# Three search levels of the second diffusion step asked for one tile ahead: a graph network block on one core

## The chip, the cores and the metric

One core of a Trainium2 chip runs the whole program. The metric is device time in microseconds of one execution, median of 3.

## The reference

With N = 3327 nodes, 256 features and a sparse 0/1 matrix `adj`:

```python
h = relu(layernorm(x));  x = x + (adj != 0) @ (h @ W + b) / deg[:, None]
X = relu(layernorm(x));  S = adj + eye
Rf, Rb = S / rowsum(S), S / colsum(S)[:, None]
Xf = Xb = Xa = X;  Z = 0
for s in range(2):
    logits = (Xa @ W1) @ W2 @ (Xa @ W3).T
    A = softmax over the smallest set of largest entries of each row that holds 0.9 of its softmax
    Xf, Xb, Xa = Rf @ Xf, Rb @ Xb, A @ Xa
    Z += Xf @ U1[s] + Xb @ U2[s] + Xa @ U3[s]
x = x + layernorm(X + Z) * gamma + beta
```

The change concerns the line that makes `A` in the second pass (s = 1): finding, for each of 3327 rows, the threshold above which the kept probabilities add up to 0.9.

## The kernel before

The rows are cut into 26 tiles of 128 (the last partly filled). `diffusion_step(s)` is called twice. In it every engine runs its own `body(i)` for i from -2 to 27 in order, and the engines meet only at semaphores. Roles of the indices within `body(i)`: k = i-1 is the tile whose product is being made, i the one whose search ends on DVE and whose graph sums PE makes, j = i+1 the one whose levels are being searched, m = i+2 the one that has just received its logits. The probabilities of a tile live in one of three buffers `pb`.

What happens to a tile in the second step (the lines are those of the profile):

- PE makes its logits in four pieces (L1299) into the same two PSUM pairs that the transposes of another tile's probabilities use. DVE copies them to `pb` piece by piece (`take_logits`, L1188) and takes the negated maximum. ACT takes the exponential (`exponentials`, L874).
- The threshold is then narrowed in six *levels*, three rough ones on a quarter of the row (832 columns) and three fine ones on the whole row (3327). Each level is a pair of passes of ACT over the probabilities (`sums`): n = 2e is the Relu sum of level e (L892), n = 2e+1 the Sign sum (L897). POOL turns the two sums into the next trial threshold (`level(j, e)`, L808 to L822: four or five dependent instructions on 128x1 operands), and ACT's next Relu waits for that. `goal` (L794, L795) makes two constants of the tile before level 0. The first tile has three levels only.
- When all six are in (`p_ready`, L825), DVE's `search(i)` brackets the threshold (L1019 on), verifies one point by a pass over the row (L1043), makes the part of the row below the cut (L1052), finds the largest entries in 16 segments (L1057), takes the logits of tile i+2, sorts 40 candidates (L1062, L1064), and ends with 16 replacements (L1116) and one subtraction over the whole row, L1119. After L1119 the tile's probabilities are masked.
- PE transposes the masked probabilities in four chunks (L1326), ACT copies each chunk to SBUF (L916, called the pt copy below), PE multiplies it with `xa` (L1334). The two chunks in flight share two PSUM pairs with the logits, so the order on PE is: transposes of chunks 0 and 1, product 0, transposes 2, product 1, transposes 3, logits piece 0, product 2, logits piece 1, product 3, logits 2 and 3. Logits piece 0 also needs the pt copy of chunk 2.
- PE makes the graph sums of tile i (L1380). ACT copies these in four pieces, two for each of `n = 0, 1` (L963, L965, called the sx copies). POOL adds them up (`spread`, L781), adds the tile's contribution to y (`add_z`, L787), and adds the identity to the adjacency tile (L838). ACT also copies the product (`xo_sb`, L934) and two transposed operands (`zt`, L942 and L945), and `z_sb` (L924).

Nothing plans this order. It is what the body functions say, in each engine's own queue. For ACT the list `STEPS[c]` says which sums of tile j follow the pt copy of chunk c (c = 0 to 3), which follow the `xo_sb` copy (`STEPS[4]`) and which the `zt` copies (`STEPS[5]`). For POOL, `EARLY` is the first level that `body(i)` treats for tile j, the levels below it being treated for tile m one body earlier.

Of the kernel before, what the change touches and what calls it, by code (L numbers as in the profile page):

```python
# [44 lines left out]
def gnn_program(nc, x, adj, W, b, W1, W2, W3, U1, U2, U3, gamma, beta, out):  # L45
# [7 lines left out]
    T = -(-N // P)  # L53
# [17 lines left out]
    ROUGH = (0, 3)  # L71
    BISECTIONS = (4, 3)
    ACT_BISECTIONS = (3, 3)
    EARLY_BISECTIONS = (0, 1)
    AIM = (6.0, 16.0)
    CUT_AIM = (6.0, 24.0)
    VERIFIED = (0, 1)
# [595 lines left out]
    def diffusion_step(s):  # L673
        first = s == 0
        AB, EARLY, SUB = ACT_BISECTIONS[s], EARLY_BISECTIONS[s], ROUGH[s]
        G, R = SEGMENTS[s], SORTED[s]
# [4 lines left out]
        def S2(name):  # L681
            return sem2(f"step_{name}")
# [4 lines left out]
        def step_sweep(eng, body):  # L687
            for i in range(-2, T + 2):
                body(Idx(0, i, s * T, 6))
# [13 lines left out]
        with nc.Block() as block:  # L703
# [66 lines left out]
            @block.gpsimd  # L770
            def _(pool):
                if first:
                    for v in pb:
                        nc.gpsimd.memset(v[:, N:NP], 0.0).then_inc(S("p_pad"), 1)

                def spread(i):

                    pool.wait_ge(S2("sx_lo")[i.slot], sums_copied(i))
                    after(pool, "fbT_psum", i + -1)
                    for n, dst in enumerate((xf_sb, xb_sb)):  # L780
                        nc.gpsimd.tensor_tensor(dst[i.slot][:, :], t_hi[:, n, :], t256[i.slot][:, n, :], ALU.add).then_inc(S2("xfb")[i.slot], 1)  # L781

                def add_z(k):

                    pool.wait_ge(S("z_copy"), k.t + 1)
                    pool.wait_ge(S2("y_loaded")[k.slot], 16 * (k.use_here + 1))
                    nc.gpsimd.tensor_tensor(y_sb[k.slot][:, :], z_sb, y_sb[k.slot][:, :], ALU.add).then_inc(S("y_sum"), 1)  # L787

                def goal(j):

                    u = j.third
                    pool.wait_ge(S("exp"), j.n + 1)
                    share = nucleus_pad[:, :] if j.t == T - 1 else NUCLEUS
                    nc.gpsimd.tensor_scalar(targets[u][:, :], mass[u][:, 0:1], share, None, ALU.mult)  # L794
                    ch.link(nc.gpsimd.tensor_scalar(over[u][:, 5:6], mass[u][:, 0:1], (NUCLEUS - 1.0) * WSUB / N, None, ALU.mult))  # L795

                def level(j, e):

                    if not j.inside(T) or e >= LEVELS[s][j.t]:
                        return  # L800
                    u, last, f = j.third, e == LEVELS[s][j.t] - 1, e - SUB
                    if e == 0:
                        goal(j)
                    o, g = over[u], f + 1
                    t = rough_t[u][:, e:e + 1] if f < 0 else thr[u][:, 2 + f:3 + f]
                    up, down = math.exp(MOVES[s][e]), math.exp(-MOVES[s][e])
                    pool.wait_ge(S3("sums")[u], levels_before(s, j.t) + e + 1)
                    ch.link(nc.gpsimd.tensor_scalar(o[:, 2:3], o[:, 1:2], float(WSUB if f < 0 else N), t, ALU.add, ALU.mult))  # L808
                    if f < 0:
                        m, enough = o[:, 3:4], o[:, 5:6]  # L810
                        ch.link(nc.gpsimd.tensor_scalar(m, o[:, 2:3], -0.5, o[:, 0:1], ALU.mult, ALU.add))  # L811
                    else:
                        m, enough = mass[u][:, 2 + f:3 + f], targets[u][:, :]
                        ch.link(nc.gpsimd.tensor_scalar(m, o[:, 2:3], 0.5, o[:, 0:1], ALU.mult, ALU.add))  # L814
                    if g < BISECTIONS[s]:
                        ch.link(nc.gpsimd.tensor_scalar(o[:, 4:5], m, enough, up - down, ALU.is_ge, ALU.mult))  # L816
                        if g < 0:
                            ch.link(nc.gpsimd.tensor_scalar(rough_t[u][:, e + 1:e + 2], o[:, 4:5], down, t, ALU.add, ALU.mult))  # L818
                        else:
                            ch.link(nc.gpsimd.tensor_scalar(thr[u][:, 2 + g:3 + g], o[:, 4:5], down, t, ALU.add, ALU.mult))  # L820
                            if not last:
                                ch.link(nc.gpsimd.tensor_scalar(minus_t[u][:, g:g + 1], thr[u][:, 2 + g:3 + g], -1.0, None, ALU.mult))  # L822
                    pool.sem_inc(S3("point")[u], 1)  # L823
                    if last:
                        pool.sem_inc(S("p_ready"), 1)  # L825

                pool.wait_ge(S("search_consts"), 1)
                ch = Chain(pool, f"step_levels_{s}")

                def body(i):  # L830
                    j, k, m = i + 1, i + -1, i + 2
                    if not first and k.inside(T):
                        spread(k)
                    if not first and (i + -2).inside(T):
                        add_z(i + -2)
                    if i.inside(T):
                        pool.wait_ge(S2("at_loaded")[i.slot], 16 * (i.use + 1))
                        nc.gpsimd.tensor_tensor(at[i.slot][:, i.t, :], at[i.slot][:, i.t, :], ident16[:, :], ALU.add)\  # L838
                            .then_inc(S2("st_ready")[i.slot], 1)
                    for e in range(EARLY, SUB + ACT_BISECTIONS[s]):  # L840
                        level(j, e)
                    if not first:
                        level(m, 0)
                    if first and k.inside(T):
                        pool.wait_ge(S2("xfb")[k.slot], 2 * (k.use + 1))
                        pool.wait_ge(S2("fb_stored")[1 - k.slot], 16 * (k + 1).use)
                        ch.add(nc.gpsimd.tensor_copy(fb_sb[:, 0:D], xf_sb[k.slot][:, :]))
                        ch.link(nc.gpsimd.tensor_scalar(xk_sb[:, :], xb_sb[k.slot][:, :], kappa[:, :], None, ALU.mult))
                        ch.link(nc.gpsimd.tensor_copy(fb_sb[:, 2 * D:3 * D], xk_sb[:, :]))
                        nc.gpsimd.tensor_tensor(fb_sb[:, D:2 * D], xf_sb[k.slot][:, :], fb_sb[:, 0:D], ALU.subtract)\  # L850
                            .then_inc(S2("fb_lo")[k.slot], 1)
                        nc.gpsimd.tensor_tensor(fb_sb[:, 3 * D:4 * D], xk_sb[:, :], fb_sb[:, 2 * D:3 * D], ALU.subtract)\
                            .then_inc(S2("fb_lo")[k.slot], 1)
                step_sweep(pool, body)
                if not first:
                    pool.wait_ge(sem("scale_in"), 32)
                    pool.wait_ge(sem("x1_in"), 16)
                    for t in range(T):
                        nc.gpsimd.tensor_tensor(x1_in[:, t, :], x1_in[:, t, :], beta_bc, ALU.add).then_inc(sem("x1_beta"), 1)

            @block.scalar
            def _(act):
                act.wait_ge(S("search_consts"), 1)

                STEPS = ((), (0,), (1,), (2, 3), (4,), (5,)) if first else ((), (2, 3), (4, 5), (6, 7), (8, 9, 10), (11,))
                relus = Chain(act, "step_relu_sum", base=sum(sum(LEVELS[q]) for q in range(s)))
                signs = {}

# [32 lines left out]
                def body(i):  # L901
                    j, k, m = i + 1, i + -1, i + 2
# [51 lines left out]
                    if i.inside(T):  # L954
                        act.wait_ge(S("sx_psum"), i.n + 1)
                        if first:
                            for n, sc in enumerate((rinv, cinv)):
                                nc.scalar.activation(t256[i.slot][:, n, :], bank[5][:, D:2 * D], ACT.Copy, scale=sc[:, i.t, :])\
                                    .then_inc(S2("sx_lo")[i.slot], 1)
                        else:  # L960
                            act.wait_ge(S2("xfb")[1 - i.slot], 2 * (i + 1).use)
                            for n, sc in enumerate((rinv_s, cinv_r)):
                                nc.scalar.activation(t_hi[:, n, :], bank[5 + n][:, 0:D], ACT.Copy, scale=sc[:, i.t, :])\  # L963
                                    .then_inc(S2("sx_lo")[i.slot], 1)
                                nc.scalar.activation(t256[i.slot][:, n, :], bank[5 + n][:, D:2 * D], ACT.Copy, scale=sc[:, i.t, :])\  # L965
                                    .then_inc(S2("sx_lo")[i.slot], 1)
                    if not first and i.static and i.t == T - 1:
                        layernorm_sqrt(act, 2, 0, T - 2)
                step_sweep(act, body)
# [452 lines left out]
```

## Time and profile before

| | us |
|---|---|
| median of 3 runs | 2429.49 (2428.2 to 2429.57) |
| the profiled execution, its own time | 2429.49 |
| its span in the profile | 2427.7 |
| busy: PE, DVE, ACT, POOL | 1973.3, 1950.0, 1702.9, 824.5 |

The span is that of the instructions; the execution's own time is 1.8 us longer. The second diffusion step takes a little under half of the span, from about 1.22 ms on. Two engines are busy for some 80% of it, so no single busy figure tells what sets the time, and the waits have to be read.

### The profile page before, as it was taken

The numbers are of one execution on the slowest core, as the hardware profiler recorded it, in microseconds if no ns is written. First come the engines' busy times: TensorE is split into PE (matmuls) and PEld (weight loads), VectorE is DVE, ScalarE is ACT, GpSimd is POOL, SyncE is SP. The second block draws the span as 40 slices with busy tenths as digits, with TensorE's granted clock in tenths as the row PEclk, the third lists the DMA queues.
The fourth block names the chain that finished last, engine by engine and source line by source line (L and its number), as shares of the span: only waits on it lengthen the run. The fifth ranks groups of instructions, "written<-read, shape, count | busy, mean of one in ns | idle before, by whom it ended". The sixth has DMA issues, their size and how long they took to land. (4 is left out here: it accounts for less than half of the span.)

```text
span 2427.7 us, 33017 instructions
## 1 busy us (share of the span) xinstructions
PE 1973.3 (81%) x10002; PEld 1293.6 (53%) x10002; DVE 1950.0 (80%) x6082; ACT 1702.9 (70%) x1806; POOL 824.5 (34%) x1438
## 2 busy tenths in 40 slices
PE   2999664999999999998928887888878878788783
PEld 1555322666666666666615555555555555555552
DVE  6777657888888888888468888888888888888875
ACT  4444137888888888888348778787787877877740
POOL 2000042444444444444332433334333342332413
PEclk9999876999999999999968999999999989999996
DMA  6777220011111111111060010010100101001023
GB/s 232 278 284 283 85 100 32 27 50 50 50 50 50 50 50 50 50 47 48 26 219 18 20 40 20 23 38 20 40 21 20 40 20 40 21 20 40 19 70 122
DMA packets 65726, 167.62 MB, mean 69 GB/s; under 512 B 7037, under 2 KB 45307, under 8 KB 61947
## 3 DMA queue, kind: packets, MB, share of 16 engines
q1 hardware_dynamic: 65530, 165.43, 19.6%
q8 instruction: 72, 1.18, 0.2%
q14 instruction: 124, 1.02, 0.1%
HBM read 117.95 MB, written 47.45 MB: 68 GB/s over the span
## 5 line engine op out<-in xcount | busy, mean ns | idle before, releaser
L1334 PE MATMUL banks<-xa,pt 128*128 128x256 f32 x2704 | 686.4, 409 | 149.4 <-ACT pt L916 149.4
L1334 PEld LDWEIGHTS banks<-xa,pt 128*128 128x128 f32 x2704 | 535.6, 204 | 306.2 <-ACT pt L916 161.4
L892 ACT ACTIVATE junk_a<-pb_all,minus_t 128x3327 f16<-128x3327 f32 x151 | 463.9, 3072 | 226.9 <-POOLq L823 226.5
L897 ACT ACTIVATE junk_a<-pb_all,minus_t 128x3327 f16<-128x3327 f32 x151 | 463.3, 3068 | 2.6
L1380 PE MATMUL banks<-region,at 128*128 128x512 f16 x2028 | 451.3, 382 | 0.0
L808 POOL TENSOR_SCALAR over<-over,points 128x1 f32<-128x1 f32 x151 | 108.0, 715 | 920.0 <-ACT junk_a L897 919.9
L1380 PEld LDWEIGHTS banks<-region,at 128*128 128x128 f16 x2028 | 199.7, 99 | 231.9 <-issue 7.1
L1188 DVE TENSOR_SCALAR_CACHE_REDUCE pb_all<-banks 128x1024 f32<-128x1024 f32 x260 | 210.9, 849 | 111.5 <-PE banks L1299 108.7
L1299 PE MATMUL banks<-keys,qs 64*128 64x512 f32 (+1 forms) x832 | 201.3, 580 | 87.7 <-DVE pb_all L1188 47.7
L916 ACT ACTIVATE pt<-banks 128x896 f32<-128x896 f32 x208 | 173.5, 865 | 111.8 <-PE banks L1326 111.8
L1057 DVE MAX8 junk_v<-below 128x8 f32<-128x208 f32 (+1 forms) x624 | 222.4, 432 | 2.2
L1052 DVE SCALAR_TENSOR_TENSOR below<-pb_all,cur 128x3327 f32<-128x3327 f32 x52 | 203.1, 3906 | 1.9
L1388 PE MATMUL banks<-u_sb,zt 128*128 128x256 f32 x624 | 157.7, 405 | 42.4 <-ACT zt L945 42.4
L1326 PE MATMUL banks<-ident,pb_all 128*128 128x128 f32 x1352 | 180.1, 279 | 13.0 <-issue 6.6
L1326 PEld LDWEIGHTS banks<-ident,pb_all 128*128 128x128 f32 x1352 | 157.8, 144 | 26.6 <-issue 14.5
L874 ACT ACTIVATE pb_all<-pb_all,negmax 128x3327 f32<-128x3327 f32 x52 | 159.2, 3062 | 12.8 <-DVE negmax L1193 12.8
L1299 PEld LDWEIGHTS banks<-keys,qs 64*128 64x128 f32 x832 | 69.7, 193 | 174.0 <-DVE pb_all L1188 69.0
L1005 DVE SCALAR_TENSOR_TENSOR below<-pb_all,points 128x3327 f32<-128x3327 f32 x31 | 114.2, 3685 | 51.9 <-POOLq L825 51.8
L1388 PEld LDWEIGHTS banks<-u_sb,zt 128*128 128x128 f32 x624 | 120.0, 199 | 61.2 <-ACT zt L942 44.6
L533 PE MATMUL banks<-region,at 128*128 128x512 f16 x676 | 151.5, 381 | 0.0
L1116 DVE MATCH_REPLACE8 below<-junk_v,below 128x208 f32<-128x208 f32 x416 | 143.5, 359 | 0.0
L892 ACT ACTIVATE junk_a<-pb_all,rough_t 128x832 f16<-128x832 f32 x78 | 77.6, 995 | 48.6 <-POOLq L823 47.6
(222 smaller groups left out, 2928.3 us busy)
## 6 DMA issues: line engine op xcount, KB each, us to landing
at<-adjT_d SPq DMA_DIRECT2D x52, 832.0 KB, 4.9
region<-in_adj_dram SPq DMA_DIRECT2D x25, 1663.5 KB, 8.0
adjT_d<-at SPq DMA_DIRECT2D x26, 832.0 KB, 3.9
fb_d<-fb_sb SPq DMA_DIRECT2D x26, 256.0 KB, 2.0
region<-fb_d SPq DMA_DIRECT2D x2, 3328.0 KB, 18.7
y_d<-y_sb SPq DMA_DIRECT2D x50, 128.0 KB, 1.9
x_d<-pb_all SPq DMA_DIRECT2D x1, 3328.0 KB, 10.4
qs<-q_d SPq DMA_DIRECT2D x104, 32.0 KB, 4.1
```

The source lines that it names most:

```text
L874: nc.scalar.activation(p, p, ACT.Exp, bias=negmax[u][:, :], accum_out=mass[u][:, 0:1]).then_inc(S("exp"), 1)
L892: nc.scalar.activation(junk_a[:, 0:w], pb[u][:, 0:w], ACT.Relu, scale=sign, bias=t, accum_out=over[u][:, 0:1])\
L897: nc.scalar.activation(junk_a[:, 0:w], pb[u][:, 0:w], ACT.Sign, scale=sign, bias=t, accum_out=over[u][:, 1:2])\
L916: nc.scalar.activation(pt[sl][:, 0:n * P], pt_ps[sl][:, 0:n * P], ACT.Copy).then_inc(S2("pt")[sl], 1)
L1052: ch.link(nc.vector.scalar_tensor_tensor(out=below[:, 0:N], in0=p, scalar=cut, in1=p, op0=ALU.is_lt, op1=ALU.mult, accum_out=below_sum[:, :]))
L1057: ch.add(nc.vector.max(cand[:, 8 * g:8 * g + 8], below[:, g * W8:(g + 1) * W8]))
L1188: nc.vector.tensor_scalar(halves_of_p[:, h:h + n, a:a + w], halves_of_bank[:, h:h + n, 0:w], 1.0, -3.0e38, ALU.mult, ALU.max, accum_out=mi ...
L1299: nc.tensor.matmul(pt_ps[c % 2][:, h * CW:h * CW + w], qs[j.slot][r, :], keys[r, s * HW + c0:s * HW + c0 + w], start=True, stop=True).then ...
L1326: last = nc.tensor.transpose(pt_ps[sl][:, t * P:(t + 1) * P], p[:, (t0 + t) * P:(t0 + t + 1) * P], ident[:, :])
L1334: last = nc.tensor.matmul(bank[4][:, 0:D], pt[sl][:, t * P:(t + 1) * P], xa[:, t0 + t, :], start=(t0 + t == 0), stop=(t0 + t == T - 1))
L1380: last = nc.tensor.matmul(bank[5 + n][:, :], at[i.slot][:, t, :], mov, start=(t == 0), stop=(t == T - 1))
L1388: last = nc.tensor.matmul(bank[7][:, 0:D], zt[:, q, :], u_sb[:, q // KD, q % KD, :], start=(q == 0), stop=(q == 5))
```

## The change

In the second step three levels instead of one are treated a body earlier. POOL gets `level(m, 1)` and `level(m, 2)` behind `level(m, 0)` at the end of its body, and no longer treats these levels for j in the next one. ACT issues the sums of level 1 of tile m between the sx copies of n = 0 and n = 1, and those of level 2 behind the sx copies of n = 1. The remaining sums, those of levels 3 to 5, are spread anew over the gaps of the next body. No instruction is added or removed, and the first step is as before.

```diff
-    EARLY_BISECTIONS = (0, 1)
+    EARLY_BISECTIONS = (0, 3)
...
                     if not first:
                         level(m, 0)
...
+                    if not first:
+                        level(m, 1)
+                        level(m, 2)
...
-                STEPS = ((), (0,), (1,), (2, 3), (4,), (5,)) if first else ((), (2, 3), (4, 5), (6, 7), (8, 9, 10), (11,))
+                STEPS = ((), (0,), (1,), (2, 3), (4,), (5,)) if first else ((), (6,), (7,), (8, 9), (10,), (11,))
...
                             for n, sc in enumerate((rinv_s, cinv_r)):
...
                                 nc.scalar.activation(t256[i.slot][:, n, :], bank[5 + n][:, D:2 * D], ACT.Copy, scale=sc[:, i.t, :])\
                                     .then_inc(S2("sx_lo")[i.slot], 1)
+                                if n == 0 and m.inside(T):
+                                    for q in range(2, 4):
+                                        sums(m, q)
+                    elif not first and m.inside(T):
+                        for q in range(2, 4):
+                            sums(m, q)
+                    if not first and m.inside(T):
+                        for n in range(4, 6):
+                            sums(m, n)
```

## Rows read from the trace of the kernel before

**Rows 1.** Instructions of lines L1119 and L874 from 1270 to 2300 us, durations in ns.

```profile
L1119 DVE TENSOR_TENSOR pb_all<-pb_all,below x24: 3619/3620/3621, 1285.3 to 2284.5; 128x3327 f32<-128x3327 f32 x24
L874 ACT ACTIVATE pb_all<-pb_all,negmax x24: 3053/3062/3067, 1287.6 to 2288.4; 128x3327 f32<-128x3327 f32 x24
```

**Rows 2.** Waits from 1288 to 2288 us: who for whom, total, times, longest.

```profile
ACT junk_a L892 <- POOLq L823: 136.8, 94, 2.1
...
PE banks L1334 <- ACT pt L916: 114.3, 23, 5.8
```

**Rows 3.** Timeline of DVE, one tile: start, duration, instruction, idle before and releaser.

```profile
1806.47 3.62 DVE L1119 TENSOR_TENSOR pb_all<-pb_all,below 128x3327 f32<-128x3327 f32 x1
...
1812.97 3.68 DVE L1043 SCALAR_TENSOR_TENSOR below<-pb_all,cur 128x3327 f32<-128x3327 f32 x1
...
1818.46 4.23 DVE L1052 SCALAR_TENSOR_TENSOR below<-pb_all,cur 128x3327 f32<-128x3327 f32 x1
...
1836.75 1.23 DVE L1188 TENSOR_SCALAR_CACHE_REDUCE pb_all<-banks 128x1024 f32<-128x1024 f32 x1 [0.84 <-PE banks L1299]
...
1850.37 3.62 DVE L1119 TENSOR_TENSOR pb_all<-pb_all,below 128x3327 f32<-128x3327 f32 x1
```

**Rows 4.** Timeline of POOL, the same tile.

```profile
1809.77 0.45 POOL L808 TENSOR_SCALAR over<-over,points 128x1 f32<-128x1 f32 x1 [7.14 <-ACT junk_a L897]
...
1813.08 3.64 POOL L795 TENSOR_SCALAR over<-points 128x1 f32<-128x1 f32 x1
...
1819.16 4.11 POOL L781 TENSOR_TENSOR xb_sb<-fb_sb,t 128x256 f32<-128x256 f32 x1
...
1824.33 0.26 POOL L808 TENSOR_SCALAR over<-over,rough_t 128x1 f32<-128x1 f32 x1
...
1828.08 0.27 POOL L808 TENSOR_SCALAR over<-over,rough_t 128x1 f32<-128x1 f32 x1 [2.37 <-ACT junk_a L897]
```

**Rows 5.** Timeline of ACT, the same tile.

```profile
1809.57 3.06 ACT L874 ACTIVATE pb_all<-pb_all,negmax 128x3327 f32<-128x3327 f32 x1
...
1813.87 0.99 ACT L897 ACTIVATE junk_a<-pb_all,rough_t 128x832 f16<-128x832 f32 x1
...
1816.28 1.73 ACT L916 ACTIVATE pt<-banks 128x896 f32<-128x896 f32 x2
...
1824.30 0.92 ACT L916 ACTIVATE pt<-banks 128x896 f32<-128x896 f32 x1 [3.80 <-PE banks L1326]
1825.79 0.99 ACT L892 ACTIVATE junk_a<-pb_all,rough_t 128x832 f16<-128x832 f32 x1 [0.57 <-POOLq L823]
...
1826.90 0.99 ACT L897 ACTIVATE junk_a<-pb_all,rough_t 128x832 f16<-128x832 f32 x1
...
1829.86 3.07 ACT L892 ACTIVATE junk_a<-pb_all,minus_t 128x3327 f16<-128x3327 f32 x1 [1.28 <-POOLq L823]
...
1833.05 3.07 ACT L897 ACTIVATE junk_a<-pb_all,minus_t 128x3327 f16<-128x3327 f32 x1
...
1838.10 3.07 ACT L892 ACTIVATE junk_a<-pb_all,minus_t 128x3327 f16<-128x3327 f32 x1 [1.52 <-POOLq L823]
...
1846.33 3.07 ACT L892 ACTIVATE junk_a<-pb_all,minus_t 128x3327 f16<-128x3327 f32 x1 [1.88 <-POOLq L823]
...
1853.19 3.07 ACT L874 ACTIVATE pb_all<-pb_all,negmax 128x3327 f32<-128x3327 f32 x1
```

**Rows 6.** Timeline of PE, the same tile, and the first product of the next.

```profile
1817.26 6.24 PE L1334 MATMUL banks<-xa,pt 128*128 128x256 f32 x14 [5.35 <-ACT pt L916]
1823.33 0.93 PE L1326 MATMUL banks<-ident,pb_all 128*128 128x128 f32 x7
...
1827.76 1.13 PE L1299 MATMUL banks<-keys,qs 64*128 64x512 f32 x4
...
1860.89 4.92 PE L1334 MATMUL banks<-xa,pt 128*128 128x256 f32 x14 [5.08 <-ACT pt L916]
```

**Rows 7.** One stretch: length, busy of PE, PEld, DVE, ACT, POOL; granted clock; DMA.

```profile
1817.30:1823.30 6.00, 6.00 (x14) 4.73 (x15) 5.77 (x11) 3.15 (x6) 5.55 (x6) 0.50 0.00 1
```

## Prediction

> **What bounds the kernel now.** I read the page first: PE and DVE are each busy for about 80% of the span, ACT for 70%. None of them is full, so I looked at the second step as a repeating pattern. The instructions of L1119, which end each tile's search, stand 24 times between 1285.3 and 2284.5 us [rows 1]: 999.2 us for 23 tiles, 43.45 us each. Then the waits: ACT stands 136.8 us for POOL's threshold updates, and PE stands 114.3 us for ACT's pt copy [rows 2]. Last I laid one tile of the four engines side by side [rows 3 to 6]. The reader should see a ring and not one full engine: ACT sums, POOL updates, ACT sums again, and at the same time DVE masks, PE transposes, ACT copies, PE multiplies and makes logits, DVE takes them.
>
> The second thing to see is that POOL stands still while DVE runs one of its three long passes. L795 normally takes 0.2 to 0.3 us like its neighbours, but here it starts 0.11 us after L1043 and ends at 1816.72, 0.07 after L1043 ends at 1816.65. The second L781 starts during L1052 and ends at 1823.27, after L1052's end at 1822.69. L808 at 1809.77 lasts 0.45 instead of 0.27 and ends 0.13 after L1119 does at 1810.09 [rows 3, 4]. POOL's updates beside DVE's many short instructions are not stretched (L808 at 1824.33 takes 0.26). So I take each long pass of DVE as a gate that is closed to POOL.
>
> **A frame for one tile.** Let M be the end of L1119. In the tile of the rows M is 1810.09. First pt copy: M+6.19. First piece of logits on PE: 11.48 after that copy. Third take of DVE (1836.75): 8.99 after the logits start. Next M (1853.99): 17.24 after the take. Sum 43.90 [rows 3, 5, 6]. The last three terms are chains inside PE and DVE, which the change doesn't touch, if ACT has chunks 2 and 3 copied in time. What it touches is the first term: how long after M the first pt copy starts.
>
> **The change part by part.** It adds and removes no instruction, and no DMA is moved. ACT's four rough passes (levels 1 and 2, 0.99 us each, 4.2 us in all with their spacing) go from behind the pt copies to in front of them. ACT runs in order, so the first pt copy now waits for these four passes and for two updates of POOL between them. Before, both updates were covered: under the first by the pt copies and PE's first product (ACT's wait of 3.80 at 1824.30 is for PE), the second nearly so (1.28 us of wait) [rows 5].
>
> Prices of one link [rows 4, 5]: Relu to Sign of a rough level 1.11 (1825.79 to 1826.90); Sign start to POOL's first instruction 1.18 (1826.90 to 1828.08); an update of four instructions, from its start to the next Relu, 1.46 (1824.33 to 1825.79), so 1.20 behind its first instruction's end; one of five 1.78 (1828.08 to 1829.86), or 1.51 behind it; ACT free for the next thing 0.99 after a rough Sign starts.
>
> Now where the gates stand: L1119 holds M-3.62 to M, L1043 M+2.88 to M+6.56, L1052 M+8.37 to M+12.05 or M+12.6 (3.68 long, or 4.23 as in the row) [rows 3]. In the row the search began as soon after M as DVE gets there, with the levels already in, so the changed kernel can't start it sooner.
>
> I have to assume where M stands against the exponential (E), and check it at the end. Level 0 of tile m reaches POOL at E+5.48 (Sign at E+4.30, plus 1.18) [rows 5]. Assume that this falls under L1119, that is, E is some 5.5 to 9.1 us ahead of M (up to 10.5 one of the four instructions still falls under it). Then:
> - level 0: the first instruction ends M+0.13, Relu of level 1 at M+1.33, Sign M+2.44, POOL reached M+3.62: L1043 has the gate since M+2.88. The first instruction ends M+6.69.
> - level 1: Relu of level 2 at M+7.89, Sign M+9.00, first pt copy M+9.99. POOL reached at M+10.18, under L1052.
> - level 2: ends there M+12.2 to 12.7, Relu of level 3 M+13.7 to 14.2, over at M+16.9 to 17.4. It stands in ACT's order ahead of the copy of chunk 2, which PE's order makes ready at M+17.5. So that copy is not late.
>
> So the first pt copy comes at M+9.99 and not at M+6.19. The next term, copy to logits, depends on TensorE's clock: the first product took 6.24 us in the row, 4.92 in the next tile [rows 6], and the profile shows a granted clock of 0.50, the lower level of 1.2 GHz, through the first [rows 7], after 5.35 us in which PE had stood. In the changed kernel PE stands about 9.2 us there (its first transposes end near M+1.8, the product starts M+10.97). I take 11.0 us for the term, the middle of 10.2 (with 4.92) and 11.5 (with 6.24). If the low clock should last through the next product of 3.2 us too, up to 12.5 or 13.
>
> Sum: 9.99 + 11.0 + 8.99 + 17.24 = 47.2 us per tile, 3.8 more than 43.45. With 10.2 for the second term it is 46.4, with 12.5 48.7.
>
> **Check of the assumption.** From the first pt copy ACT has to do: the copy of chunk 2, which PE makes ready (8.02 after the first copy in the row, 1824.30, with the 11.5 term; 7.54 with 11.0), the Sign of level 3 0.82 later at 8.36, then Sign to Relu of level 4 5.05, Relu 4 to Relu 5 8.23, Relu 5 to the next exponential 6.86 [rows 5]. E comes 28.5 after the copy, M 11.0 + 8.99 + 17.24 = 37.2 after it. So M stands 8.7 us behind E, whatever it was one tile earlier, and E+5.48 is M-3.2: under L1119, which began at M-3.62. In the kernel before, M is near E+0.5 (1810.09 against 1809.57). The pattern therefore moves within one tile to where three updates in a row meet three closed gates.
>
> The Trainium skill, page "SBUF — State Buffer", section "Who interferes with whom", has it that VectorE and GpSimd share a pair of ports, which an instruction of VectorE with two inputs in SBUF holds whole against a GpSimd instruction that reads SBUF, until it ends; the trace agrees (L795: 3.64 us). By a sharing of bandwidth instead the three updates would be only somewhat slower, and the sum would be near the faster rival below.
>
> **What is hidden or given back.** ACT loses its 3.80 wait for PE and two short waits, which is worth nothing while DVE and PE set the ring. POOL's `spread`, which shared the gate with L1052 (4.23 instead of 3.68), now comes after level 2, near M+14: DVE gets about 0.55 back, but then it waits for logits, which come at M+21 where it is ready near M+18. `spread` has time until PE needs it behind product 3, near M+30. The sx copies of n = 1 come later by 2 to 3 us; PE's next graph sums are most of a tile away. `add_z` and the identity are as little urgent. Cost 0 for each; without this cover 0.7 to 1.5 us per tile.
>
> **Ends of the step.** The first tile of the pattern starts from M = E+1.26 (1285.3 plus 3.62, against 1287.6) [rows 1]. There level 0 is caught by L1043 and level 1 by L1052, the first pt copy comes at E+16.7, the next M 37.2 later at E+53.9, and this interval is 52.7. At the end of the step the last search starts about 1.8 later against the last M, since ACT reaches its `xo_sb` copy later. Total: 52.7 + 22 x 47.2 + 1.8 = 1092.9 against 999.2, so +94 us. The profiled execution's own time (2429.49; its span is 2427.7) is the median of the runs too, so the forecast is 2523 us, 3.9% slower. Its own range follows from 46.4 and 48.7: 2429.5 + 75 to + 127, 2505 to 2556; I cut the top to 2548, since in the tile of the rows the transposes behind the first product were back at a normal 0.93 us.
>
> **Rivals.**
> - *Faster: level 0 gets past L1119.* If POOL's update of level 0 is not held by that subtraction (the row shows only the last 0.3 us of such an overlap), Relu 1 comes at E+6.94 = M-1.7, and Relu 2 at M+2.1, ahead of L1043. Then Sign 2 is at M+3.2, the pt copy at M+4.2, and a tile takes 4.2 + 11.0 + 8.99 + 17.24 = 41.4: with the same long first interval 52.7 + 22 x 41.4 + 1.8 = 965, 34 us less, 2395 us. It decides at M = E+10.5 with the gate, or at any M without it. For: the margin is 1.8 us. Against: L808 ends 0.13 behind L1119 [rows 3, 4]. Chance 0.12.
> - *Alternation.* If low clock through two products pushes M beyond E+10.5, level 0 slips past, the next tile takes 3.4 + 11.0 + 8.99 + 17.24 = 40.6, PE stands shorter, and M falls back. Tiles of 40.6 and about 48 in turn give 44.4 on the mean, +20 to +30 us, 2455. Chance 0.09.
> - *No change.* ACT's order turns out to be all covered, because DVE already waits for the logits (0.84 us before the third take) and the ring takes up the delay. For that the pt copy would have to stand within 0.4 us of M+6.2. Chance 0.04.
> - The forecast, every tile caught: 0.75.
>
> A measurement of this kernel tells about 0.2% (5 us) from no change. Faster 0.12, within 0.2% 0.04, slower 0.84. The range that holds 8 in 10 takes the forecast's own and reaches down to the alternation: 2450 to 2548.
>
> **What would show it.** In the profile after: L1119 every 46.4 to 48 us; the wait of PE's L1334 for the pt copy at 8 to 9.5 us per tile (now 5.0); POOL's first instruction of levels 0 (L808), 1 and 2 each stretched over 1 us and ending 0.1 behind L1119, L1043 and L1052; L1052 down to 3.68; `spread` not stretched; M 8 to 9 us behind E; DVE waiting 3 to 5 us for the first piece of logits. I would be wrong if a level-0 update is found unstretched while L1119 runs, if M stands elsewhere against E, or if the copy of chunk 2 is late behind Relu 3.

## The result

The changed kernel takes 2497.4 us (2494.7 to 2497.9) against 2429.5: ratio 1.028, interval 1.026 to 1.030. It is 2.8% slower; the forecast was 3.9% slower, 2523 us. The profiled execution took 2493.0 us with a span of 2491.2, so 63.5 us more than the span before.

The first view is the two lines that repeat once per tile, the subtraction that ends the search (now L1131) and the exponential (now L877), with the count and first and last start. They answer to [rows 1].

```profile
L1131 DVE TENSOR_TENSOR pb_all<-pb_all,below x24: 3619/3620/3620, 1282.6 to 2349.8; 128x3327 f32<-128x3327 f32 x24
L877 ACT ACTIVATE pb_all<-pb_all,negmax x24: 3052/3061/3065, 1284.9 to 2344.7; 128x3327 f32<-128x3327 f32 x24
```

Between the first and the 24th subtraction there are 1067.2 us instead of 999.2: 68.0 more. The pattern starts 2.7 us earlier than before, and what follows it is some 1.8 us shorter, which gives the 63.5. So the time was lost in the repeating part of the second step and nowhere else. The profiled execution is 4.4 us quicker than the median of the runs; no trace shows where those 4.4 us lie.

These are the waits from 1288 to 2308 us, that is over 22 tiles; [rows 2] has those of 23 tiles before:

```profile
ACT junk_a L895 <- POOLq L823: 246.9, 110, 4.1
DVE pb_all L1200 <- PE banks L1311: 198.4, 66, 11.3
...
PE banks L1346 <- ACT pt L919: 187.0, 22, 13.1
```

ACT's wait for POOL's updates rose from 136.8 to 246.9 us, PE's wait for the pt copy from 114.3 us (5.0 for each of 23 tiles) to 187.0 us (8.5 for each of 22). ACT did no more work than before; it stands in another place.

One tile of the changed kernel. DVE's timeline first, with its three long passes (L1131, L1055, L1064) and the next subtraction; compare [rows 3]:

```profile
1889.04 3.62 DVE L1131 TENSOR_TENSOR pb_all<-pb_all,below 128x3327 f32<-128x3327 f32 x1
...
1892.59 0.23 DVE L1031 TENSOR_SCALAR least<-points,target 128x5 f32<-128x5 f32 x1
...
1894.83 3.68 DVE L1055 SCALAR_TENSOR_TENSOR below<-pb_all,cur 128x3327 f32<-128x3327 f32 x1
...
1900.31 3.68 DVE L1064 SCALAR_TENSOR_TENSOR below<-pb_all,cur 128x3327 f32<-128x3327 f32 x1
...
1913.25 1.23 DVE L1200 TENSOR_SCALAR_CACHE_REDUCE pb_all<-banks 128x1024 f32<-128x1024 f32 x1 [4.38 <-PE banks L1311]
...
1920.94 1.22 DVE L1200 TENSOR_SCALAR_CACHE_REDUCE pb_all<-banks 128x1024 f32<-128x1024 f32 x1 [0.84 <-PE banks L1311]
...
1934.56 3.62 DVE L1131 TENSOR_TENSOR pb_all<-pb_all,below 128x3327 f32<-128x3327 f32 x1
```

POOL in the same tile; compare [rows 4]. The three L808 are the first instructions of the updates of levels 0, 1 and 2:

```profile
1889.45 3.34 POOL L808 TENSOR_SCALAR over<-over,rough_t 128x1 f32<-128x1 f32 x1 [1.84 <-ACT junk_a L900]
...
1896.34 2.31 POOL L808 TENSOR_SCALAR over<-over,rough_t 128x1 f32<-128x1 f32 x1 [2.37 <-ACT junk_a L900]
...
1902.13 2.00 POOL L808 TENSOR_SCALAR over<-over,rough_t 128x1 f32<-128x1 f32 x1 [2.37 <-ACT junk_a L900]
...
1906.48 0.73 POOL L781 TENSOR_TENSOR xb_sb<-fb_sb,t 128x256 f32<-128x256 f32 x1
```

An instruction that takes 0.27 us takes 3.34, 2.31 and 2.00 us. They end at 1892.79, 1898.65 and 1904.13; the three passes end at 1892.66, 1898.51 and 1903.99. Each ends 0.13 to 0.14 us behind the pass it fell under. From the second tile of the pattern on all tiles do so, with 3.0 to 3.35, 2.31 and 1.99 to 2.00 us. The addition of L781, which took 4.11 us before, takes 0.73 again: the changed kernel traded its place under the pass for that of a level update.

ACT and PE, to be read against [rows 5, 6]:

```profile
1901.94 1.70 ACT L919 ACTIVATE pt<-banks 128x896 f32<-128x896 f32 x2
...
1905.63 3.07 ACT L895 ACTIVATE junk_a<-pb_all,minus_t 128x3327 f16<-128x3327 f32 x1 [1.71 <-POOLq L823]
...
1908.69 0.90 ACT L919 ACTIVATE pt<-banks 128x896 f32<-128x896 f32 x1
```

```profile
1902.89 4.80 PE L1346 MATMUL banks<-xa,pt 128*128 128x256 f32 x14 [8.41 <-ACT pt L919]
...
1911.95 1.13 PE L1311 MATMUL banks<-keys,qs 64*128 64x512 f32 x4
```

With M at 1892.66 the first pt copy comes at M+9.28 (forecast 9.99, before 6.19), the logits 10.01 behind it, the third take 8.99 after them, the next M 17.24 after that. The sum is 45.5 us for this tile and 46.6 for the next, and so on in turn, 46.1 on the mean.

The same four terms, as means over the 22 tiles that follow the first interval, say where the loss is. A tile takes 46.11 us instead of 43.48. The first term, M to the first pt copy, went from 6.57 to 9.28 us. Copy to logits was 10.68 and is 10.60. The third and fourth terms, 8.99 and 17.24 us, are the same in both kernels. So the first term carries the whole loss, and the slower clock of the first product, which both kernels have, carries none of it.

### The profile page after: what moved, and what is told of

Read it like the earlier page. It is cut to its first block, busy times and chain, and to the rows that moved or that the text cites. A ratio compares the mean times of both kernels' runs of the same rounds, so it can differ in the third digit from the quotient of the medians.

```text
span 2491.2 us, 33017 instructions
## 1 busy us (share of the span) xinstructions
PE 1956.3 (79%) x10002; PEld 1286.8 (52%) x10002; DVE 1924.2 (77%) x6082; ACT 1700.4 (68%) x1806; POOL 838.4 (34%) x1438
## 4 chain that ended last, share of the span: by engine, by line
ACT 21%; issue 13%; POOL 13%; PE 4%; DVE 1%; POOLq 0%; DMA 0%; ACTq 0%; DVEq 0%; SPq 0%
ACT junk_a L900 10%; ACT junk_a L895 8%; POOL over L808 7%; PE banks L1346 3%; POOL over L816 1%; ACT pt L919 1%; POOL over L811 1%; POOL rough_t L818 1%; POOL points L820 1%; DVE region L1274 1%; POOL minus_t L822 1%; POOL points L814 1%; DVE region L1269 0%; ACT zt L945 0%; PE banks L1338 0%
## 5 line engine op out<-in xcount | busy, mean ns | idle before, releaser
L808 POOL TENSOR_SCALAR over<-over,points 128x1 f32<-128x1 f32 x151 | 104.5, 692 | 881.3 <-ACT junk_a L900 881.2
L808 POOL TENSOR_SCALAR over<-over,rough_t 128x1 f32<-128x1 f32 x78 | 185.1, 2373 | 169.2 <-ACT junk_a L900 169.1
L1338 PE MATMUL banks<-ident,pb_all 128*128 128x128 f32 x1352 | 181.6, 281 | 54.5 <-DVE pb_all L1131 34.4
L1338 PEld LDWEIGHTS banks<-ident,pb_all 128*128 128x128 f32 x1352 | 159.1, 145 | 68.0 <-issue 56.5
L1064 DVE SCALAR_TENSOR_TENSOR below<-pb_all,cur 128x3327 f32<-128x3327 f32 x52 | 191.6, 3684 | 1.9
L877 ACT ACTIVATE pb_all<-pb_all,negmax 128x3327 f32<-128x3327 f32 x52 | 159.3, 3063 | 12.9 <-DVE negmax L1205 12.9
L1400 PE MATMUL banks<-u_sb,zt 128*128 128x256 f32 x624 | 148.5, 388 | 1.1 <-ACT zt L948 1.1
```

Source lines behind the costliest of these rows:

```text
L877: nc.scalar.activation(p, p, ACT.Exp, bias=negmax[u][:, :], accum_out=mass[u][:, 0:1]).then_inc(S("exp"), 1)
L1064: ch.link(nc.vector.scalar_tensor_tensor(out=below[:, 0:N], in0=p, scalar=cut, in1=p, op0=ALU.is_lt, op1=ALU.mult, accum_out=below_sum[:, :]))
L1338: last = nc.tensor.transpose(pt_ps[sl][:, t * P:(t + 1) * P], p[:, (t0 + t) * P:(t0 + t + 1) * P], ident[:, :])
```

## Experiments

All were timed in three rounds beside the kernel before, which had a median of 2428.2 us beside the first four and of 2426.4 beside the last three. The times per tile below are those between the first and last of 24 exponentials.

**POOL's half alone.** The kernel before, with the two `level` calls and `EARLY_BISECTIONS = (0, 3)` (not shown), and nothing else:

```diff
                     if not first:
                         level(m, 0)
+                        level(m, 1)
+                        level(m, 2)
```

> The kernel before with only POOL's half of the change: levels 1 and 2 of tile m are treated at the end of POOL's body, ahead of spread, add_z and the identity. ACT's order is as before. If the loss is ACT's order, this is no slower than before: level 1 no longer waits behind spread, 0 to 0.6 us less per tile, 2415 to 2431 us. Rival, that spread and add_z coming later hold PE or DVE up: 2440 us or more.

Measured: 2409.5 us, ratio 0.992 (0.991 to 0.994), 42.7 us per tile. `spread` and `add_z` come later and nobody misses them; level 1 no longer stands behind them. So the loss appears only with ACT's half. The gain, 19 us, is more than the range I expected. POOL's updates are held in this kernel too: in the tile of 1843 us the first instructions of levels 0 and 1 take 2.63 and 1.98 us. But in ACT's order the first pt copies stand ahead of the sums that wait for these updates, and the first term is 5.54 us on the mean. Being held by a pass of DVE costs only what stands behind it in ACT's order.

**One level alone.** Level 1's passes between the sx copies and its update at the end of POOL's body, level 2 and the rest where they were in the kernel before. Against the changed kernel:

```diff
-    EARLY_BISECTIONS = (0, 3)
+    EARLY_BISECTIONS = (0, 2)
...
-                        level(m, 2)
...
-                STEPS = ((), (0,), (1,), (2, 3), (4,), (5,)) if first else ((), (6,), (7,), (8, 9), (10,), (11,))
+                STEPS = ((), (0,), (1,), (2, 3), (4,), (5,)) if first else ((), (), (4, 5), (6, 7), (8, 9, 10), (11,))
...
-                    if not first and m.inside(T):
-                        for n in range(4, 6):
-                            sums(m, n)
```

> The change for level 1 alone: its two passes between the sx copies, its update at the end of POOL's body; level 2 and all later sums stay where they were in the kernel before. Theory of the gates, walked through as in the prediction: the mask ends about 1 us behind the exponential, level 0 then waits for the verifying pass, the first pt copy comes at E+11.7, the rest of ACT's chain takes 35.8: about 47 us per tile, as slow as the whole change or slower, 2495 to 2530 us. Rival, cost in proportion to the passes set in front of the pt copy: half of the loss, 2455 to 2470 us.

Measured: 2530.6 us, ratio 1.042 (1.040 to 1.044), 47.7 us per tile, at the upper end of the expected range. Half of the passes moved, and it costs half as much again as moving all of them. Cost in proportion to the passes is out. The first pt copy stands at M+10.75 on the mean, the other terms are 10.8, 8.99 and 17.24 us. The timeline of POOL in this kernel shows why one level is enough: the exponential is at 1858.10 and the mask at 1859.56, only 1.5 us apart as the expectation had it, and levels 0 and 1 fall under the verifying and the cutting pass (L1051 to 1866.16, L1060 to 1871.64).

```profile
1863.66 2.63 POOL L808 TENSOR_SCALAR over<-over,rough_t 128x1 f32<-128x1 f32 x1 [1.83 <-ACT junk_a L899]
...
1869.79 1.98 POOL L808 TENSOR_SCALAR over<-over,rough_t 128x1 f32<-128x1 f32 x1 [2.37 <-ACT junk_a L899]
```

**Long passes in four pieces,** in the changed kernel and in the kernel before:

```diff
-                        ch.add(nc.vector.tensor_tensor(p, p, below[:, 0:N], ALU.subtract))
+                        for c0, c1 in PIECES:
+                            ch.add(nc.vector.tensor_tensor(p[:, c0:c1], p[:, c0:c1], below[:, c0:c1], ALU.subtract))
```

and the same for the verifying and the cutting pass, with their four partial sums added up.

> The changed kernel, with DVE's three long passes of each tile of the second step (verify, cut, subtraction) cut into four pieces each of about 0.9 us, so that an update of POOL has to wait for a piece and not for a pass. DVE's work is the same apart from 9 more instruction starts and two small sums per tile. Theory of the closed gates: the three updates of levels 0 to 2 come through with at most 0.9 us of delay each instead of 2 to 3.4, the first pt copy moves from 17.9 us behind the exponential to 12.8 to 14.5, a tile takes 41 to 43 us instead of 46.1, and the kernel needs 2385 to 2430 us. Rival, that the cost is only the four passes of ACT and two updates set in front of the pt copy: nothing changes but DVE's added starts, 2495 to 2510 us.

> The kernel before, with the same three passes in four pieces. In it the updates behind DVE's passes are covered by PE's first product, except that level 1 comes about 0.6 us late. Theory of the gates: 0 to 0.7 us less per tile, 2413 to 2432 us; the gates cost the kernel before next to nothing because other work stands there. Rival, that POOL's waits are a cost of DVE's passes wherever they stand: the kernel before gains as much as the changed one does.

Measured: the changed kernel in pieces 2499.2 us (ratio to before 1.029, 1.027 to 1.031), no better than without; the kernel before in pieces 2411.2 (0.993, 0.992 to 0.995), 17 us better, a little below the expected range. By the letter of what I had written the first result speaks for the rival. POOL's timeline in that kernel says otherwise. These are the four instructions of the update of level 1:

```profile
1896.84 1.12 POOL L810 TENSOR_SCALAR over<-over,rough_t 128x1 f32<-128x1 f32 x1 [2.38 <-ACT junk_a L902]
1898.05 0.91 POOL L813 TENSOR_SCALAR over<-over 128x1 f32<-128x1 f32 x1
1899.07 0.93 POOL L818 TENSOR_SCALAR over<-over 128x1 f32<-128x1 f32 x1
1900.09 0.27 POOL L820 TENSOR_SCALAR rough_t<-over,rough_t 128x1 f32<-128x1 f32 x1
```

And these are the second, third and fourth piece of DVE's verifying pass:

```profile
1896.74 1.08 DVE L1057 SCALAR_TENSOR_TENSOR below<-pb_all,cur 128x832 f32<-128x832 f32 x1
...
1897.75 1.08 DVE L1057 SCALAR_TENSOR_TENSOR below<-pb_all,cur 128x832 f32<-128x832 f32 x1
...
1898.76 1.08 DVE L1057 SCALAR_TENSOR_TENSOR below<-pb_all,cur 128x832 f32<-128x832 f32 x1
```

Each of POOL's first three instructions ends 0.13 to 0.16 us behind one piece, and the next one, which depends on it, finds the next piece already running. From the start of the first to the end of the fourth the update takes 3.5 us here and 3.4 us in the changed kernel without pieces (1896.34 to 1899.76). The first pt copy comes at M+8.96 on the mean, only 0.3 us sooner than at M+9.28, and the search is 0.2 us longer for the added instructions. The experiment had not removed what it meant to remove, and left both theories standing. In the kernel before, pieces do remove something: POOL's second L781, held for 4.11 us in about three of four tiles, takes 0.73 us in all of them, and the first term falls from 6.57 to 5.50 us.

**One operand instead of two.** So I took the second SBUF operand away from the three passes, in both kernels:

```diff
-                        ch.link(nc.vector.scalar_tensor_tensor(out=below[:, 0:N], in0=p, scalar=cur[:, 0:1], in1=p,
-                                                               op0=ALU.is_ge, op1=ALU.mult, accum_out=cur[:, 1:2]))
+                        ch.link(nc.vector.tensor_scalar(below[:, 0:N], p, cur[:, 0:1], 0.0, ALU.is_ge, ALU.add, accum_out=cur[:, 1:2]))
...
-                        ch.add(nc.vector.tensor_tensor(p, p, below[:, 0:N], ALU.subtract))
+                        ch.add(nc.vector.tensor_scalar(p, p, 1.0, 0.0, ALU.mult, ALU.add, accum_out=below_sum[:, :]))
```

and the cutting pass like the verifying one. These two kernels leave out a part of the computation: verifying and cutting count entries instead of adding them up, nothing is subtracted at the end, so no tile is masked, and the flag that would send a tile into slow extra rounds is set to zero (not shown). Their outputs are not the reference's, and only their times are compared.

> The changed kernel with each of DVE's three long passes in the second step reading one operand from SBUF instead of two: verify and cut count entries instead of adding them up, the last pass copies the probabilities onto themselves instead of subtracting, and the flag that would send a tile into the slow rounds is set to zero. So thresholds and kept entries are not the reference's, and the time shows the order of work alone. Theory of the gates (a pass that reads two operands of SBUF shuts POOL out, instruction by instruction, which is why four short pieces did as much harm as one long): POOL's updates now run at 0.27 us an instruction beside the passes, the first pt copy comes 12.8 us behind the exponential instead of 17.9, a tile takes 41 to 42 us, 2375 to 2400 us. Rival, cost by the order of ACT's passes alone: no change, 2490 to 2500.

> The kernel before with the same edit of the three passes, and the same parts of the computation left out. Theory of the gates: level 1 comes earlier, ACT's wait for PE's product stays, about 42.4 us per tile instead of 43.45, 2400 to 2415 us. With the gates gone in both, the change itself should then gain about 1 us per tile instead of losing 2.6. Rival, that ACT's order is the cost: the changed kernel stays 60 us or more above this one.

Measured: the changed kernel 2349.0 us (ratio to before 0.968, 0.967 to 0.970), 40.2 us per tile; the kernel before 2388.8 (0.984, 0.983 to 0.986), 42.1 per tile. Both are faster than the ranges expected, by 26 and 11 us. The first pt copy itself comes 12.9 us behind the exponential in the changed one, as walked through (12.8):

```profile
1803.18 3.06 ACT L877 ACTIVATE pb_all<-pb_all,negmax 128x3327 f32<-128x3327 f32 x1
...
1816.06 1.70 ACT L919 ACTIVATE pt<-banks 128x896 f32<-128x896 f32 x2
```

What came on top there is the copy-to-logits term, 9.81 us on the mean instead of 10.60. Two of the three passes of DVE in the changed kernel, now of one operand:

```profile
1808.32 3.61 DVE L1133 TENSOR_SCALAR_CACHE_REDUCE pb_all<-pb_all 128x3327 f32<-128x3327 f32 x1
...
1814.12 3.68 DVE L1055 TENSOR_SCALAR_CACHE_REDUCE below<-pb_all,cur 128x3327 f32<-128x3327 f32 x1
```

POOL's first instruction of levels 0 and 2 beside them:

```profile
1808.74 0.27 POOL L808 TENSOR_SCALAR over<-over,rough_t 128x1 f32<-128x1 f32 x1 [1.83 <-ACT junk_a L900]
...
1816.25 0.26 POOL L808 TENSOR_SCALAR over<-over,rough_t 128x1 f32<-128x1 f32 x1 [2.37 <-ACT junk_a L900]
```

The passes last as long as before (3.61 and 3.68 us), so DVE is busy as long with them. POOL's instructions under them are back at 0.27, and in no tile does the first instruction of levels 0 to 2 take more than 0.31. With that the changed kernel gains 148 us, the kernel before 38, and the change itself turns from 68 us slower into 40 us faster. The rival that ACT's order alone is the cost is out. The order costs what it does because the updates between the moved passes fall under DVE's passes.

**A faster version.** POOL's half, and ACT's pt copies of the first two chunks directly behind the exponential:

```diff
                     if m.inside(T):
                         exponentials(m)
+                    if not first and i.inside(T):
+                        pt_copy(i, 0)
+                        pt_copy(i, 1)
                     if not first and m.inside(T):
                         for n in range(0, 2):
                             sums(m, n)
```

with the next body copying chunks 2 and 3 only (`if k.inside(T) and (first or c >= 2)`).

> A version meant to be faster: POOL's half of the change (levels 1 and 2 of tile m at the end of POOL's body), ACT's levels as in the kernel before, and ACT's pt copies of chunks 0 and 1 moved up to directly behind the exponential, ahead of level 0. Theory: what matters is how soon after the mask PE gets its first chunks. The copy comes at E+3.2 instead of E+6.7, PE's wait there falls from 5 to about 2 us and its clock stays up, ACT no longer waits for PE before chunk 2, and the chain of levels sets about 41.4 us per tile: 2375 to 2395 us. Rival, that the chain of levels alone sets the time: level 0 now comes 1.7 us later, so 0 to 1.7 us per tile slower than POOL's half alone, 2410 to 2450 us.

Measured: 2372.0 us, ratio 0.978 (0.976 to 0.979), 41.2 us per tile, 54 us less than the kernel before. POOL's half alone had saved 19 beside its own runs of the kernel before, so some 36 come from the pt copies. PE's first product and the transposes after it:

```profile
1826.87 3.29 PE L1343 MATMUL banks<-xa,pt 128*128 128x256 f32 x14 [2.13 <-ACT pt L918]
1829.99 0.93 PE L1335 MATMUL banks<-ident,pb_all 128*128 128x128 f32 x7
```

and the stretch from 1822 to 1832 us, with the granted clock behind POOL's busy time:

```profile
1822.00:1832.00 10.00, 7.87 (x50) 6.67 (x49) 7.65 (x29) 9.97 (x16) 5.28 (x8) 1.00 0.00 0
```

PE stands 2.13 us instead of 5.35, the granted clock stays at 1.00 (2.4 GHz), and the product takes 3.29 us instead of 4.9 to 6.2. It does so in 22 of the 23 tiles from 1332 to 2238 us; in the other, at 1414.80, it took 4.97 us after the same 2.13 us. Against POOL's half alone the first term fell from 5.54 to 3.66 us and copy to logits from 10.90 to 8.71, 4.1 us together. The two later terms grew by 2.6 us (8.99 to 9.68 and 17.24 to 19.17), so other waits now set a part of the tile. How the rest divides between the earlier copy and the clock, no run separates.

## Why the prediction was right, and where it was off

- **The ring as the frame.** Right in its terms: the two that the change doesn't touch were 8.99 and 17.24 us in every steady tile of the changed kernel, as before. But the row is one tile of four. From 1680 us on the first term before goes 5.9, 7.2, 7.0 and 6.2 us in turn, and the tiles take 42.3, 43.6, 44.2 and 43.9; the forecast added up the last kind (43.90) and compared with the mean (43.45).
- **The gates.** Right, and shown by taking the second operand away: the instructions that held POOL, a TENSOR_TENSOR and two SCALAR_TENSOR_TENSOR, became a form with one. The page "SBUF — State Buffer" of the Trainium skill, section "Who interferes with whom", says that a VectorE instruction with at most one SBUF input doesn't contend with GpSimd outside the 2-port modes; these two kernels agree with it, 0.27 us instead of 3.34. The operation changed together with the number of operands, so the runs alone do not separate the two.
- **Where M stands.** Right: the exponential of this tile is 8.77 us ahead of M (8.7 forecast; 8.6 in the other tiles), and level 0 does fall under the subtraction. The first interval was 52.8 us (52.7 forecast). The faster rival and the alternation did not come: M stayed short of E+10.5, and the subtraction did hold level 0. (By its own figures the alternation, 44.4 us per tile, would have come to +32 us, not +20 to +30, and 46.4 us per tile to +76, not +75; neither moves the forecast.)
- **The first pt copy, M+9.99: off by 0.71, one step of it wrong.** I wrote that the changed kernel "can't start" the search sooner than in the row. It does. There the search began 0.66 us after M, here L1031 starts at 1892.59, 0.07 before L1131 ends. The 0.66 was not DVE's own: in the row the last update of the tile itself, L808 at 1809.77, was held by the subtraction until M+0.13, and DVE waited for that update's end. So the levels were not "already in", as I had written:

```profile
1810.75 0.23 DVE L1019 TENSOR_SCALAR least<-points,target 128x5 f32<-128x5 f32 x1 [0.66 <-POOLq L825]
```

With the levels in long before, both later gates open 0.7 us earlier and with them the copy. Over 22 tiles that is 16 us.
- **The copy-to-logits term, 11.0: it measured 10.0 and 11.1 in turn,** 10.60 on the mean; 9 us over 22 tiles. PE stood 8.41 us here instead of 5, and its clock came back no later than before: the first product took 4.80 and about 5.9 us. The granted clock was 0.67 on the mean over 1902.9 to 1907.5 and 0.55 over 1948.4 to 1954.3, so a part of either product ran at the lower level, but the feared case of a second product at the lower clock did not come. Why it alternates is open.
- **Chunk 2.** One sign that I had named for being wrong did show, without a price. In every second tile its copy starts as the Relu of level 3 ends (1908.69), some 0.2 us after PE's transposes (L1338 at 1907.53, 0.93 us long). The logits were not held by it: they start 3.66 us after the second product, as in the row.
- **The ends.** The step's start came 2.7 us sooner and its end 1.8 shorter, where I had 0 and 1.8 longer. The trace shows it, no run explains it.
- **Hidden work.** Right: L781, `add_z` and the identity cost nothing, L1064 takes 3.68 us, and DVE turns its gain into a wait for logits (4.38 us). `spread` and `add_z` come later in POOL's half alone too, and that kernel is faster.

The two terms and the ends make 16 + 9 + 6 = 31 us, which is what lies between the forecast of +94 and the span's +63.5.

## What to carry to other kernels

In this kernel a chain of tiny dependent instructions on GpSimd came onto the path while VectorE ran long passes that read two operands from SBUF. Look for instructions that end 0.1 us after one of VectorE's. Cutting the long pass into four pieces did not help a chain of four (2499.2 us against 2497.4), since the pieces follow each other; it did help the kernel before, where a single addition had been held. The one-operand form helped in both, and so does another place for the chain or for what stands behind it. When sums are moved on an in-order engine, ask first what stands behind them that another engine needs: here the two PSUM copies, whose moving forward gave some 36 us with the same instructions.

## What the runs showed of the hardware

A VectorE pass over 128x3327 fp32 takes the same time with one SBUF operand and a sum (3.61 to 3.68 us) as with two (3.62 to 3.68) while GpSimd waits beside it. With a second operand an instruction of GpSimd beside the pass went from 0.27 to up to 3.35 us. The hold also goes the other way: in the kernel before, where one of POOL's additions L781 (128x256) ran as the two-operand pass L1052 began, the pass took 4.11 to 4.23 us, and 3.68 in the one tile where none did. The hold is per instruction: of back-to-back pieces that start 1.0 us apart, each let at most one instruction of the chain through, 0.91 to 1.12 us long.
